# Positions and a residual added by GpSimd instead of identity matmuls, reciprocals spread by transposes

## What was changed

The embedding's product with the identity and the positions goes; GpSimd adds the positions to Hs in SBUF after ScalarE's copy, and the readers of Hs wait for that add. The product of the identity with H1 goes; GpSimd adds H1 to Y after Y's copy, and the store waits for it. ScalarE's copy of H1 moves from t = 15 to t = 16 and waits for the add that reads the same buffer. Two of the products that spread rwide become transposes. The embedding's products (now 20 a group instead of 24) are dealt out anew.

```diff
--- before.py
+++ after.py
@@ -59,7 +59,7 @@
     PAIRS = T // 2 + 1
     NT = T * NG
     TAILR = 64 // H
-    EMBED = (0, 0, 5, 5, 3, 3, 3, 3, 2)
+    EMBED = (0, 0, 4, 4, 3, 3, 2, 2, 2)
     NB = 5
     PE_LAG = 4
     UNITS = [(0, 1, 2)] + [(t, t + 1) for t in range(3, T, 2)]
@@ -208,6 +208,7 @@
 
         embedded = sem("embedded")
         h_copied = sem("h_copied")
+        h_added = sem("h_added")
         stat_step = sem("stat_step")
         var_exp = sem("var_exp")
         newton = sem("newton")
@@ -281,6 +282,7 @@
         xs_copied = sem("xs_copied")
         y_done = sem("y_done")
         y_copied = sem("y_copied")
+        y_added = sem("y_added")
 
         N_W_LOADS = 18
 
@@ -395,7 +397,7 @@
 
                     p = s.parity(1)
                     settle(sp, s.group(1) + 1, s.group(1) - 1)
-                    sp.wait_ge(h_copied, s.group(1) + 1)
+                    sp.wait_ge(h_added, s.group(1) + 1)
                     sp.wait_ge(proj_done, past(s.group(1) - 1))
                     sp.dma_start(HR[p][:, :, :], Hs[:, :, :]).then_inc(hr_copied, 16)
                 if s.runs(-1):
@@ -411,7 +413,7 @@
                         sp.dma_start(QM[p][rows, :, h, :], QT[rows, :, :]).then_inc(q_spread[p], 16)
                 if s.runs(4):
                     g = s.group(4)
-                    sp.wait_ge(y_copied, g + 1)
+                    sp.wait_ge(y_added, g + 1)
                     dst = out[G * g:G * g + G] if s.known() else out[bass.ds(G * g, G)]
                     sp.dma_start(dst.rearrange("b (c p) d -> p b c d", p=LC),
                                  Y[:, :, :].rearrange("p (b c) d -> p b c d", b=G)) \
@@ -529,6 +531,22 @@
                         pool.tensor_scalar(rwide[:, :, :],
                                            rinv[:, 1:T].rearrange("p (n a) -> p n a", a=1).broadcast_to([128, T - 1, E]),
                                            1.0, None, ALU.mult).then_inc(rwide_made, 1)
+                    if t == 9 and s.runs(0):
+
+                        g = s.group(0)
+                        if s.known() and g == 0:
+                            pool.wait_ge(posb_ready, 1)
+                        pool.wait_ge(h_copied, g + 1)
+                        pool.tensor_tensor(Hs[:, :, :].rearrange("p (i c) d -> p i c d", i=G),
+                                           Hs[:, :, :].rearrange("p (i c) d -> p i c d", i=G),
+                                           posb[:, :, :].rearrange("p (a c) d -> p a c d", a=1)
+                                           .broadcast_to([LC, G, 2, D]), ALU.add).then_inc(h_added, 1)
+                    if t == 15 and s.runs(4):
+
+                        p, g = s.parity(4), s.group(4)
+                        pool.wait_ge(y_copied, g + 1)
+                        pool.wait_ge(h1_copied, g + 1)
+                        pool.tensor_tensor(Y[:, :, :], Y[:, :, :], H1[p][:, :, :], ALU.add).then_inc(y_added, 1)
                     if t == 12 and s.runs(2):
 
                         g = s.group(2)
@@ -689,7 +707,7 @@
                     dve.reciprocal(rinv[:, :], rsum[s.parity(2)][:, :]).then_inc(inv_made, 1)
 
                 if t == 9 and s.runs(0):
-                    layer_stats(Hs, h_copied, stats, mv, stat_step, newton, s.group(0))
+                    layer_stats(Hs, h_added, stats, mv, stat_step, newton, s.group(0))
                 if t == 17 and s.runs(2):
                     layer_stats(H1[s.parity(2)], h1_copied, stats2, mv2, stat2_step, newton2, s.group(2))
                 if t == 1 and s.runs(3):
@@ -890,10 +908,10 @@
                     act.wait_ge(far_made, R * g + n + 1)
                     act.activation(hotG[:, n, :], hotG[:, n, :], ACT.Relu, bias=one_col[:, 0:1], scale=-1.0) \
                        .then_inc(hotG_made, 1)
-                if t == 15 and s.runs(2):
+                if t == 16 and s.runs(2):
                     p, g = s.parity(2), s.group(2)
                     act.wait_ge(proj_done, g + 1)
-                    act.wait_ge(y_done, past(g - 1))
+                    act.wait_ge(y_added, past(g - 1))
                     act.activation(H1[p][:, :, :], pO[0:LC, 0:R * D].rearrange("p (r d) -> p r d", r=R), ACT.Copy) \
                        .then_inc(h1_copied, 1)
                 if t == 0 and s.runs(4):
@@ -996,7 +1014,6 @@
             pe.wait_ge(bv_selected, 1)
             pe.matmul(pO[0:96, 0:D], bv_sel[:, :], WT[:, 3, :], start=True, stop=True).then_inc(bv_folded, 1)
             pe.wait_ge(w_loaded, 16 * N_W_LOADS)
-            pe.wait_ge(posb_ready, 1)
             pe.wait_ge(bias_split, 7)
             pe.wait_ge(exp_sel_step, 3)
             pe.wait_ge(const_step, 4 + G)
@@ -1065,16 +1082,13 @@
                             pe.wait_ge(v_copied, past(g))
                             pe.wait_ge(xn2T_copied, past(g - 2))
                         for n in range(sum(EMBED[:t]), sum(EMBED[:t + 1])):
-                            r, part = divmod(n, QS + 1)
+                            r, part = divmod(n, QS)
                             i, c = divmod(r, 2)
                             dst = pA[0:LC, r * D:r * D + D]
-                            if part < QS:
-                                kp = min(SH, P - SH * part) * CP
-                                lo = XPAD + P * (LC * c - 2) + SH * part
-                                src = X[0:kp, i, lo:lo + P * (LC - 1) + 1:P]
-                                ins = pe.matmul(dst, src, tokWT[0:kp, part, :], start=part == 0, stop=False)
-                            else:
-                                ins = pe.matmul(dst, ident[0:LC, 0:LC], posb[:, c, :], start=False, stop=True)
+                            kp = min(SH, P - SH * part) * CP
+                            lo = XPAD + P * (LC * c - 2) + SH * part
+                            src = X[0:kp, i, lo:lo + P * (LC - 1) + 1:P]
+                            ins = pe.matmul(dst, src, tokWT[0:kp, part, :], start=part == 0, stop=part == QS - 1)
                         if t == len(EMBED) - 1:
                             ins.then_inc(embedded, 1)
                     if t == 16 and s.runs(0):
@@ -1108,9 +1122,8 @@
                         pe.wait_ge(rwide_made, g + 1)
                         for i in range(G):
                             lo = i * (T // G)
-                            pe.matmul(pA[:, i * L:i * L + 128],
-                                      rwide[:, lo:lo + H, :].rearrange("p h e -> p (h e)"),
-                                      ident[:, :], start=True, stop=True)
+                            pe.transpose(pA[:, i * L:i * L + 128],
+                                         rwide[:, lo:lo + H, :].rearrange("p h e -> p (h e)"), ident[:, :])
                             for b in range(2):
                                 pe.matmul(pA[64 * b:64 * b + 64, i * L + 128:i * L + 192],
                                           rwide[:, lo + H:lo + H + H // 2, :].rearrange("p h e -> p (h e)"),
@@ -1246,10 +1259,9 @@
                         pe.wait_ge(xs_copied, G * g + G)
                         pe.wait_ge(hotS_made, G * NSC * (g + 1))
                         dst = pD[0][0:LC, r * D:r * D + D]
-                        pe.matmul(dst, ident[0:LC, 0:LC], H1[s.parity(4)][:, r, :], start=True, stop=False)
                         for n in range(NSC):
                             ins = pe.matmul(dst, hotS[:, i, n, LC * c:LC * c + LC], XS[:, i, n, :],
-                                            start=False, stop=n == NSC - 1)
+                                            start=n == 0, stop=n == NSC - 1)
                         if r == R - 1:
                             ins.then_inc(y_done, 1)
 
```

## What the kernel has to compute

```python
h = patches @ W.T + b                      # 14x14 patches: 196 tokens of 128 per image
h = concat([cls_tok, token + pos[0], h + pos[1:]])        # 198 tokens
# attention: 8 heads; of each row of 198 scores the 26 largest are kept
topv, top_idx = top_k(Q @ K.T / 4, 26)
attn_w = scatter(softmax(topv), top_idx)
h = h + (attn_w @ V) @ Wo.T + bo           # Q, K, V from layernorm(h)
# experts choose tokens: 16 experts, 24 tokens each, of layernorm(h)
gating, index = top_k(softmax(x @ gate, over experts).T, 24)
h = h + scatter_add(index, gating * (gelu(x[index] @ w1 + b1) @ w2 + b2))
```

## Where the time went without the edit

| what | value |
|---|---|
| median of 3 runs | 2298.49 us (2292.16 to 2300.42) |
| the profiled execution's own time | 2297.61 us |
| its span | 2295.8 us |
| DVE busy | 2114.3 us (92%) |
| PE busy | 1940.0 us (85%) |
| ACT busy | 1560.5 us (68%) |
| POOL busy | 958.8 us (42%) |
| mean granted TensorE clock, share of full speed | 0.887 |

### One profiled run, no edit

How to read it: one execution, slowest core, us unless ns; L and a number is a source line. 1 busy time by engine, 2 the same in 40 slices (tenths; PEclk the granted TensorE clock), 3 DMA queues, 4 the chain that set the end, 5 groups by cost and what they waited for, 6 DMA issues and landing times. The chain is left out here.

```text
span 2295.8 us, 59765 instructions
## 1 busy us (share of the span) xinstructions
PE 1940.0 (85%) x13675; PEld 1584.7 (69%) x13675; DVE 2114.3 (92%) x10733; ACT 1560.5 (68%) x5484; POOL 958.8 (42%) x1731
## 2 busy tenths in 40 slices
PE   2567888988898889988888989888889888888888
PEld 2456667777777667777766777777767777776677
DVE  2699999999999999999999999999999999999920
ACT  1355777777777776777777777777777777777642
POOL 2123444344444444444444344444444444444331
PEclk9677889999979998999999898989998999999765
DMA  7633244443324444433344443324444433340000
GB/s 117 82 43 45 38 60 61 54 56 50 46 38 60 60 60 50 55 45 45 48 60 61 55 55 45 52 36 60 60 60 50 59 43 44 46 61 12 5 5 8
DMA packets 153133, 114.32 MB, mean 50 GB/s; under 512 B 13691, under 2 KB 148457, under 8 KB 152777
## 3 DMA queue, kind: packets, MB, share of 16 engines
q1 hardware_dynamic: 152776, 110.50, 36.2%
HBM read 90.98 MB, written 6.49 MB: 42 GB/s over the span
## 5 line engine op out<-in xcount | busy, mean ns | idle before, releaser
L640 DVE MATCH_REPLACE8 left<-top,left 128x198 f32<-128x198 f32 x2400 | 816.4, 347 | 2.2 <-issue 1.9
L577 POOL TENSOR_TENSOR prob<-left,ex 128x198 f32<-128x198 f32 x800 | 476.8, 609 | 636.7 <-DVE left L640 494.1
L627 DVE MAX8 top<-left 128x8 f32<-128x198 f32 x2400 | 740.8, 350 | 2.0 <-issue 1.1
L1263 PE MATMUL pT<-ident,prob 128*99 128x128 f32 x1600 | 365.3, 314 | 99.7 <-POOL prob L577 78.3
L965 ACT ACTIVATE ex<-pS,nmax 128x198 f32<-128x198 f32 x800 | 296.0, 423 | 179.7 <-DVE left L640 159.7
L1263 PEld LDWEIGHTS pT<-ident,prob 128*99 128x99 f32 x1600 | 238.5, 182 | 217.2 <-POOL prob L577 127.3
L958 ACT ACTIVATE nmax<-top 128x1 f32<-128x1 f32 x800 | 147.1, 199 | 296.6 <-DVE top L627 276.9
L568 POOL TENSOR_SCALAR hotS<-tok_iota,slotv 96x198 f32<-96x198 f32 x256 | 265.6, 1038 | 122.9 <-issue 98.2
L1075 PE MATMUL pA<-tokWT,X 126*99 126x128 f32 (+1 forms) x1280 | 285.3, 354 | 3.3 <-issue 3.3
L627 DVE MAX8 top<-pS 128x8 f32<-128x198 f32 x800 | 249.3, 354 | 35.6 <-issue 34.0
L973 ACT ACTIVATE extop<-top,nmax 128x26 f32<-128x26 f32 x800 | 252.9, 316 | 39.2 <-ACT extop L973 0.7
(11 more groups left out here) (160 smaller groups left out, 3313.5 us busy)
## 6 DMA issues: line engine op xcount, KB each, us to landing
X<-in_x_dram SPq DMA_DIRECT2D x192, 150.1 KB
X<-in_x_dram SPq DMA_DIRECT2D x192, 149.3 KB
X<-in_x_dram SPq DMA_DIRECT2D x192, 148.5 KB
QM<-QT SPq DMA_DIRECT2D x256, 24.8 KB, 1.9
HR<-Hs SPq DMA_DIRECT2D x32, 198.0 KB
out_dram<-Y SPq DMA_DIRECT2D x32, 198.0 KB
PT<-in_L_tok_W_dram SPq DMA_DIRECT2D x1, 294.0 KB, 2.9
PT<-in_L_ffn_b_dram SPq DMA_DIRECT2D x6, 8.0 KB
```

Source lines behind the costliest of these rows:

```text
L577: pool.tensor_tensor(prob[:, q.buf, :], left[:, q.buf, :], ex[:, q.buf, :], ALU.mult) \
L627: dve.max(top[:, q.buf, 8 * r:8 * r + 8], src).then_inc(top_found[r], 1)
L640: dve.match_replace(left[:, q.buf, :], what, src, TAKEN).then_inc(taken[r], 1)
L1263: ins = pe.transpose(pT[m.bank][0:LC, at:at + 128], prob[:, m.buf, LC * c:LC * c + LC], ident[:, :])
```

## Measured

About level: a run takes 0.31% more time than it did.

The changed kernel took 2302.72 us (median of 20 runs, 2294.03 to 2316.65) against 2296.52 us for the kernel before (20 runs): a ratio of 1.0031, 95% interval 1.0017 to 1.0046. That is 6 to 7 us slower, inside the forecast range of 2290 to 2310 us and within the forecast half per cent, yet clear of the noise, since the whole interval lies above 1. The profiled execution of the changed kernel took 2306.74 us, its span 2305.0 us.

The account below looks back on a forecast made before the run. The prediction took VectorE to bound the kernel, with no stall in the steady stretch: 2298.5 us plus 0 plus about 1 at the ends gave about 2300 us, range 2290 to 2310.

Parts of the forecast that it names:

- the likeliest case: Whole kernel: time within 0.5% of before, chance 0.80; faster by over 0.5% had 0.06, slower by over 0.5% 0.14.
- the sum: Whole kernel: 2298.5 us before, plus 0 in the steady stretch, plus about 1 at the ends, about 2300 us.
- VectorE bounds and its instructions stay as they are: Steady stretch: VectorE is busy 1982.14 of 1998.00 us, and the change leaves its instructions alone.
- what the change takes from TensorE shortens nothing by itself: Steady stretch: TensorE has idle time, so dropping eight identity products a group, each about 0.4 us, gains nothing by itself.
- the add to Hs takes 1.3 us and fits into 4.75 us: Positions: GpSimd's add takes about 1.3 us between Hs ready and VectorE's read 4.75 us later, 3 us to spare.
- H1 ends 1.85 us later, inside 3.00 us of slack: H1's moved copy: ends 1.85 us later, against 3.00 us before VectorE's read, so no stall in the steady stretch.
- the exchange at the ends is nearly even: Fill: 1.5 us of products go, a 1.4 us add comes; drain: about 2 us goes, 1.4 comes, H1 1.2 later.
- The named way to a slower kernel: 85 us of added GpSimd work slows VectorE, or H1's slack runs out by 0.4 us in 32 groups: about 2312 us.

## Afterwards

### Why the prediction was right, and what it missed

The median forecast was 2300 us, within half per cent of before; measured were 2302.72 us and a ratio of 1.0031 (1.0017 to 1.0046). The range and the likeliest case held. The reason for the small loss was not in the sum, and that the sum came within 3 us is luck: it started from a median of three runs (2298.49 us), 2 us above that of twenty (2296.52 us), and added 1 us at the ends of the kernel, where the loss does not lie.

The main cause: taking the four identity products of the residual per group off TensorE lets its granted clock fall just ahead of work that VectorE then has to wait for. With those products alone taken from the kernel before, and nothing else changed, the time rose to 1.0032 of before (1.0016 to 1.0049), as much as by the whole change. With them alone put back into the changed kernel, as work whose result is thrown away, the time fell to 0.9986 of before (0.9975 to 0.9998).

The traces show how. In each step of 25 tiles TensorE waits for VectorE's CAST, by which VectorE hands over the numbers of the routed tokens. With less work ahead of it TensorE comes there earlier and idles longer (46.0 us over the kernel after, 22.1 us before, and 35.1 us in the kernel before without the residual's products). Behind the wait the granted clock falls from 1.00 to 0.50 in most steps, and in some it stays there through a dense stretch, the output projection and the transposes of xn at tiles 15 to 17, in which TensorE is then busy 10 of 10 us. VectorE idles 1.6 to 1.8 us until the scores of tiles 17 and 18 are there; in a step whose clock has recovered they are there 1.65 us early. A step with the long low stretch lasts 67.6 us, others 66.0 us; the profiled execution after has eight, the one before one.

- That VectorE bounds and its instructions stay as they are: right. Its busy time was 2113.9 us after and 2114.3 us before, and no instruction became slower.
- That what the change takes from TensorE shortens nothing by itself: right as to gains, but this is the step that failed. It took idle time on TensorE as free, and put the middle of the kernel at zero. Less work lengthened TensorE's idle time and lowered its mean granted clock (0.866 against 0.898), and at the lower clock TensorE holds VectorE up in the slow steps. The same 27 steps in the middle of the kernel took 1794.7 instead of 1786.1 us, with VectorE busy 1772.4 and 1772.7 us.
- That the add to Hs takes 1.3 us and fits into 4.75 us: right, it took 1.27 us and left 3.4 us. That H1 ends 1.85 us later, inside 3.00 us of slack: right in that VectorE did not wait for it in the middle, and the delay was 1.66 us. But the 3.00 us were read near the end of the steady stretch; over the groups the median slack was 2.33 us before, and 0.76 us were left.
- That the exchange at the ends is nearly even: not contradicted. VectorE's first wait for Hs was 10.6 us both times, and from the last of those 27 steps to the end it took 208.0 us before and 207.0 us after. But the first CAST came at 234.3 us before, and at 237.6 and 231.5 us in two executions of the changed kernel, so profiles cannot show a difference of 1 us there.
- The named way to a slower kernel, GpSimd's work slowing VectorE or H1's slack running out, did not happen: with all of TensorE's old work put back beside the adds and the moved copy the time was 0.9997 of before. The way that did happen was not named.

The Trainium skill tells on its page "TensorE: Matmul & The Clock Gate", section "HAM oscillation — how this bites in real kernels", of a kernel whose TensorE drops to its lower clock again and again because it waits for data, about 3 to 5 us each time. The trace here agrees only in kind: the wait is 1.65 us, for VectorE's CAST and not for a transfer, and then the clock falls to 0.50. The page gives no size for a kernel that VectorE bounds; the 0.3% is this case's own.

What stays open: GpSimd's adds are not needed for the loss (1.0032 without them), and beside TensorE's old work they cost nothing that can be seen (0.9997, 0.9984 to 1.0010). But the changed kernel without the adds measured 1.0011 (0.9997 to 1.0024), which does not exclude that it loses nothing, so the adds may make the loss larger when the residual's products are gone. The transposes' share (1.0014 with products in their place) is open too, and so is why the kernel with only the residual's products back is a little faster than before. That the clock falls because of the wait ahead of the CAST, rather than because of the sum of TensorE's work in that neighbourhood, was not tried apart.

### What to carry to other kernels

An engine with idle time is not always free to be relieved: here less work on TensorE lowered its granted clock from 0.898 to 0.878 and cost 0.3%, though VectorE bounds the kernel. Before taking TensorE work out of such a kernel, look at the granted clock stretch by stretch, and at the dense stretch that follows the place where the work stood. Compare the slack of the next hand-over (here 1.65 us) with what that stretch loses at the lower clock (here the scores of one unit took 1.53 instead of 0.84 us). A cheap test is to put the removed work back as products that are overwritten: if the time comes back, the clock or the order was the price and not the work's replacement.

### What the runs showed of the hardware that was not expected

- Useless products made the kernel faster: the changed kernel took 1.0031 and 1.0037 of before without the residual's products, and 0.9986 with them as thrown-away work.
- The same program ran at 2292.64 and at 2306.74 us in two profiled executions, with three and eight steps in which the lower clock lay over the projection. In one set of 20 runs each, the spread grew with the change (2294.03 to 2316.65 us against 2289.48 to 2303.26 us); in the second set it did not (2292.64 to 2307.16 us against 2283.62 to 2298.82 us).
- A difference of less than 1 us in the moment of the fall goes with a low stretch of 17 us or of 6.8 us: in the changed kernel all eight falls up to 1.26 us after the CAST's start were long, all fourteen from 1.29 us on were short.
- Mean clock and time need not go together from kernel to kernel: the changed kernel with the residual's products back has a lower mean clock than the kernel before (0.891 against 0.897) and is a little faster (0.9986). In the middle steps of its profile no low stretch of 13 us or more begins near the CAST.
